# Reordering the seam between two graph-network stages, the hops and the last layer norm of a four-stage graph and expert kernel

### What is the reference?

```python
x = x + L0_gnn(layernorm(x))   # 4 hops: gnn += segment_sum(norm * tanh(x_i @ Wi + x_j @ Wj + bg) * x_j)
x = x + L0_ffn(layernorm(x))   # dense 1024x1024, plus a gated low-rank part (gate: top 1 of 4)
x = x + L1_gnn(layernorm(x))   # two layers: h @ W_self + mean_of_neighbours(h) @ W_neigh + b
x = x + L1_ffn(layernorm(x))   # 8 experts, each takes its top 313 nodes; gelu MLP, gated scatter-add
```

### What does the change do?

At the seam from B to C the statistics of the second pair of tiles (`stats_n(1)`) come after the last steps of B, `done_n` comes earlier, and the load `ahead(0)` is issued one step sooner. In the hops the split of `ffnW` takes two chunks in each hop; the evictions of `new_features` run one tile ahead of the low parts; the copy of `prow` lies inside `new_features`; TensorE does two tiles ahead of the columns instead of one; the reciprocal of `dinv_row` is done in four pieces. In stage D ScalarE makes the float16 part straight from `cr`, GpSimd makes `cy`, and the coefficients have three instructions fewer.

```diff
@@ -116,11 +116,14 @@
         stats(r + 2), tr(r + 1, 1), ln(r + 2, 0), work(r + 1, 0)
     tr(last, 0), ln(last, 1), work(last - 1, 1)
     stats_n(0), tr(last, 1), ln_n(0, 0), work(last, 0)
-    tr_n(0, 0), ln_n(0, 1), work(last, 1)
-    stats_n(1), tr_n(0, 1), ln_n(1, 0), done_n()
-    for step, lag in steps:
-        if lag == 1:
-            step(last, 1)
+    tr_n(0, 0), ln_n(0, 1), work(last, 1), done_n()
+    ends = [step for step, lag in steps if lag == 1]
+    for step in ends[:-1]:
+        step(last, 1)
+    tr_n(0, 1)
+    for step in ends[-1:]:
+        step(last, 1)
+    stats_n(1), ln_n(1, 0)
 
 
 def staged_on(loop, stats, tr, ln, work, per=0):
@@ -169,7 +172,7 @@
     with loop(0, 2) as r:
         load(r + 3, 0), store(r, 1), again(r + 1, 0)
         load(r + 3, 1), store(r + 1, 0), again(r + 1, 1)
-    store(2, 1), again(3, 0), store(3, 0), again(3, 1), ahead(0), store(3, 1), again(4, 0), ahead(1)
+    store(2, 1), again(3, 0), ahead(0), store(3, 0), again(3, 1), store(3, 1), again(4, 0), ahead(1)
     store(4, 0), again(4, 1), store(4, 1)
 
 
@@ -516,7 +519,7 @@
             step.link(v.bn_aggr(mv[:, 1, :], bstat[:, 1]))
             ln_coefficients(v, step, L, mv, lnv)
 
-        def ln_coefficients(v, step, L, mv, lnv):
+        def ln_coefficients(v, step, L, mv, lnv, single=False):
             ve, z, z2 = lnv[:, 0, :], lnv[:, 3, :], lnv[:, 4, :]
             step.link(v.tensor_scalar(ve, mv[:, :, 1], EPS, None, ALU.add))
 
@@ -524,8 +527,11 @@
             step.link(v.tensor_scalar(z.bitcast(I32), z.bitcast(I32), -1.0, float(0x5F3759DF), ALU.mult, ALU.add))
             c_ = 1.0
             for _ in range(3):
-                step.link(v.tensor_tensor(z2, z, z, ALU.mult))
-                step.link(v.tensor_tensor(z2, z2, ve, ALU.mult))
+                if single:
+                    step.link(v.scalar_tensor_tensor(z2, z, ve, z, ALU.mult, ALU.mult))
+                else:
+                    step.link(v.tensor_tensor(z2, z, z, ALU.mult))
+                    step.link(v.tensor_tensor(z2, z2, ve, ALU.mult))
                 step.link(v.scalar_tensor_tensor(z, z2, -3.0 * c_ * c_, z, ALU.add, ALU.mult))
                 c_ *= -2.0 * c_ * c_
             v.tensor_scalar(lnv[:, 1, :], z, SA / c_, None, ALU.mult)
@@ -535,15 +541,14 @@
             v.wait_ge(L.hi, L.m + 2 * i + j + 1)
             v.tensor_tensor(lo, y[:, j % y.shape[1], :], hi, ALU.subtract).then_inc(L.lo, 1)
 
-        def ln_scalar(s, L, i, j, xt, y, hi, free=none, each=False):
+        def ln_scalar(s, L, i, j, xt, y, hi):
             t = 2 * i + j
-            s.wait_ge(L.aff, L.r + (t if each else i) + 1)
+            s.wait_ge(L.aff, L.r + i + 1)
             yt = y[:, j % y.shape[1], :]
             if y.shape[1] == 1:
                 s.wait_ge(L.lo, L.m + t)
             s.activation(yt, xt[:, j, :], ACT.Identity, scale=lnv[:, 1, j:j + 1], bias=lnv[:, 2, j:j + 1]).then_inc(L.y, 1)
             s.wait_ge(L.y, L.n + t + 1)
-            free(i, j)
             s.activation(hi, yt, ACT.Copy).then_inc(L.hi, 1)
 
         def transposes(pe, L, i, j, hi, lo, bank=0):
@@ -633,7 +638,7 @@
 
             uses = [0, 0]
 
-            def convert(src, n, width, hi, lo, done, buf):
+            def convert(src, n, width, hi, lo, done, buf, turn=None):
 
                 def load(c, j):
                     g.dma_start(buf[:, j, 0:width], src(c)).then_inc(s_stage[j], 16)
@@ -650,9 +655,13 @@
                 u0 = list(uses)
                 load(0, 0), load(1, 1)
                 with step.loop(0, n // 2 - 1, 6) as r:
+                    if turn:
+                        turn(r)
                     for j in range(2):
                         split(2 * r + j, j, r + 1 + u0[j])
                         load(2 * r + 2 + j, j)
+                if turn:
+                    turn(n // 2 - 1)
                 for j in range(2):
                     split(n - 2 + j, j, n // 2 + u0[j])
                     uses[j] += n // 2
@@ -690,11 +699,18 @@
                 v = w.rearrange("(c p) n -> c p n", p=P)
                 return lambda c: v[c] if isinstance(c, int) else v[bass.ds(c, 1)].rearrange("o p n -> (o p) n")
 
-            def whole(w, dst, done, buf=stage):
-                convert(slices(w), KT, 1024, lambda c: tile_of(dst[:, 0], c), lambda c: tile_of(dst[:, 1], c), done, buf)
+            def whole(w, dst, done, buf=stage, turn=None):
+                convert(slices(w), KT, 1024, lambda c: tile_of(dst[:, 0], c), lambda c: tile_of(dst[:, 1], c), done, buf, turn)
+
+            def hop_turn(r):
+                if isinstance(r, int):
+                    g.wait_ge(s_hlo, NT * (2 * HOPS - 1) + 2)
+                else:
+                    g.wait_ge(s_abc, r + 2)
+                    g.sem_inc(s_tick, 1)
 
             g.wait_ge(s_hlo, 2 * NT + 2)
-            whole(a["ffnW"], wa, s_wf)
+            whole(a["ffnW"], wa, s_wf, turn=hop_turn)
             g.wait_ge(s_bcc, 1)
             for j in range(2):
                 g.wait_ge(s_xg[j], 16 * (NT // 2))
@@ -725,6 +741,14 @@
             whole(a["wn1"], wa, s_wn1)
             with g.Fori(0, NT // 2) as r:
                 for j in range(2):
+                    g.wait_ge(D_.aff, D_.r + 2 * r + j + 1)
+                    g.sem_inc(s_tick, 1)
+                    g.wait_ge(D_.lo, D_.m + 2 * r + j)
+                    g.sem_inc(s_tick, 1)
+                    g.tensor_scalar(cy[:, 0, :], cr[:, j, :], lnv[:, 1, j:j + 1], lnv[:, 2, j:j + 1],
+                                    ALU.mult, ALU.add).then_inc(D_.y, 1)
+                    g.wait_ge(D_.y, D_.n + 2 * r + j + 1)
+                    g.sem_inc(s_tick, 1)
                     ln_low(g, D_, r, j, cy, dyh[:, j, 0, :], dyh[:, j, 1, :])
 
 
@@ -920,6 +944,8 @@
                 sp.sem_inc(s_tick, 1)
                 sp.wait_ge(D_.y, D_.n + 2 * i + j + 1)
                 sp.sem_inc(s_tick, 1)
+                sp.wait_ge(D_.hi, D_.m + 2 * i + j + 1)
+                sp.sem_inc(s_tick, 1)
                 sp.dma_start(cr[:, j, :], rows(self_d, 2 * i + 2 + j)).then_inc(s_N_res[1][j], 16)
 
             store_out(0, 0)
@@ -1118,14 +1144,14 @@
                 pe.sem_inc(s_tick, 1)
                 chain()
                 sources(k, 1, 0)
-                tile_hop(k, 1, 0, 0, k % 2)
+                with pe.Fori(0, 2) as d:
+                    tile_hop(k, 1, 0, d, k % 2)
                 pe.wait_ge(s_prow, k + 1)
                 for t in range(3):
                     ins = pe.matmul(ps[0:TP, 6, 32 * t:32 * t + 32], prow[:, t * P:t * P + TP],
                                     sel[:].rearrange("p q n -> p (q n)"), start=True, stop=True)
                 ins.then_inc(s_cols, 1)
-                with pe.Fori(1, 3) as d:
-                    tile_hop(k, 1, 0, d, k % 2)
+                tile_hop(k, 1, 0, 2, k % 2)
                 pe.wait_ge(s_abc, k + 2)
                 broadcast_a()
                 with pe.Fori(3, 5) as d:
@@ -1564,16 +1590,19 @@
                 s.wait_ge(s_dl, t + 1)
                 s.activation(rtmp[:, j, 24:32], rtmp[:, j, 8:16], ACT.Exp, scale=UNSCALE, bias=rtmp[:, j, 17:18]).then_inc(s_dex, 1)
 
-            def h_stored(i, j):
+            def ln_d(i, j):
+                s.wait_ge(D_.aff, D_.r + 2 * i + j + 1)
                 if not (isinstance(i, int) and i == 0):
                     s.wait_ge(s_h[j], 16 * i)
+                s.activation(dyh[:, j, 0, :], cr[:, j, :], ACT.Identity, scale=lnv[:, 1, j:j + 1],
+                             bias=lnv[:, 2, j:j + 1]).then_inc(D_.hi, 1)
 
             def first_high():
                 s.wait_ge(s_wld[0], 16)
                 s.activation(w1b[:, 0, 0, :], w_st0[:], ACT.Copy, scale=SW).then_inc(s_whi, 1)
 
             chained(lambda a_, b_, _: s.Fori(a_, b_), [
-                (lambda i, j: ln_scalar(s, D_, i, j, cr, cy, dyh[:, j, 0, :], h_stored, each=True), 0),
+                (ln_d, 0),
                 (lambda i, j: evacuate(s, copy16, D_, i, j, 0, dyT[:, j, 0, :, 0:TP]), 1), (route, 2)], early=first_high)
 
 
@@ -1798,17 +1827,29 @@
                                         ALU.subtract).then_inc(s_hlo, 1)
 
             def new_features(k, h, ring, split=True):
-                for d in range(5):
+
+                def evict(d):
                     t = 5 * h + d
                     v.wait_ge(s_half, 10 * k + t + 6)
                     v.scalar_tensor_tensor(gn[:, t, :], ps[0:TP, d, :], dsc[:, t:t + 1], gn[:, t, :],
                                            ALU.mult, ALU.add).then_inc(s_gev, 1)
+
+                def low(d):
+                    t = 5 * h + d
+                    v.wait_ge(s_ghi, 10 * (k + 1) + t + 1)
+                    return v.scalar_tensor_tensor(tile_of(gp2[:, 1], ring * NT + t), gn[:, t, :], dis16[:, t:t + 1],
+                                                  tile_of(gp2[:, 0], ring * NT + t), ALU.mult, ALU.subtract)
+
+                evict(0)
+                for d in range(1, 5):
+                    evict(d)
```

(23 more changed lines are left out.)

### What did one profiled run look like?

The page is one execution under the profiler, slowest core; times in us unless marked ns, Lnnn a source line. Parts: engine busy times, 40 slices in busy tenths (PEclk is TensorE's granted clock), DMA queues, the critical chain, the costliest instruction groups (busy, mean ns, idle before and its releaser), DMA issues.

```text
span 1720.0 us, 30722 instructions
## 1 busy us (share of the span) xinstructions
PE 1515.6 (88%) x9054; PEld 813.7 (47%) x9054; DVE 918.1 (53%) x2102; ACT 632.5 (37%) x858; POOL 386.2 (22%) x355
## 2 busy tenths in 40 slices
PE   5788767799999998789999998999988925999996
PEld 4344334344445454344445444444544524766764
DVE  5766585857577886544142222223326665556542
ACT  3767763446444544222011221001122222555541
POOL 4446205400000110270260004400001111233222
PEclk9889878899999999899999998999999955999998
DMA  6000002000034332441310112321023433767853
GB/s 233 13 20 26 8 0 74 25 0 0 0 124 154 111 134 86 135 143 65 111 60 1 49 49 99 134 98 37 0 99 110 146 145 110 219 197 218 255 139 51
DMA packets 55685, 158.16 MB, mean 92 GB/s; under 512 B 6980, under 2 KB 8467, under 8 KB 55608
## 3 DMA queue, kind: packets, MB, share of 16 engines
q1 hardware_dynamic: 43704, 115.57, 18.9%
q0 software_dynamic: 11904, 41.62, 9.6%
HBM read 115.39 MB, written 41.78 MB: 91 GB/s over the span
## 4 chain that ended last, share of the span: by engine, by line
PE 47%; issue 26%; DVE 13%; ACT 6%; POOL 3%; DMA 2%; ACTq 1%; DVEq 1%; SPq 0%; POOLq 0%
PE ps L1159 12%; PE ps L1346 7%; PE ps L1330 6%; PE ps L1230 5%; PE ps L1075 2%; PE ps L1076 2%; PE ps L1077 2%; PE ps L996 2%; PE ps L556 2%; DVE hm L1790 2%; ACT th L1450 2%; DVE gn L1804 1%; PE ps L1318 1%; DVE bstat L512 1%; POOL wa L647 1%
## 5 line engine op out<-in xcount | busy, mean ns | idle before, releaser
L1159 PE MATMUL ps<-wa,tb 128*128 128x512 f16 x960 | 214.3, 384 | 6.9 <-DVEq L2083 5.2
L1230 PE MATMUL ps<-adj,nm 128*128 128x512 f16 (+1 forms) x960 | 178.5, 345 | 2.9 <-DVEq L2042 1.6
L1075 PE MATMUL ps<-gp,hop 128*128 (+1 forms) x400 | 154.4, 386 | 29.7 <-DVE hop L1795 18.6
L1076 PE MATMUL ps<-gp,hop 128*128 (+1 forms) x400 | 154.0, 385 | 0.0
L1077 PE MATMUL ps<-gp,hop 128*128 (+1 forms) x400 | 153.9, 385 | 0.0
L1159 PEld LDWEIGHTS ps<-wa,tb 128*128 (+1 forms) x960 | 93.8, 99 | 119.6 <-issue 10.9
L1230 PEld LDWEIGHTS ps<-adj,nm 128*128 x960 | 93.4, 97 | 88.4 <-issue 4.4
L1547 ACT ACTIVATE tb<-cx 128x512 f32 (+1 forms) x48 | 26.8, 559 | 282.5 <-DVE cx L2032 282.5
L1346 PE MATMUL ps<-wa,hT 128*105 128x512 f16 x576 | 126.8, 379 | 1.7 <-issue 1.7
L1159 PE MATMUL ps<-wb,hop 128*128 128x512 f16 x480 | 109.2, 389 | 0.0
L1159 PE MATMUL ps<-wa,hop 128*128 128x512 f16 x480 | 106.6, 383 | 2.9 <-DVEq L1969 2.9
(11 more groups left out here) (349 smaller groups left out, 2474.2 us busy)
## 6 DMA issues: line engine op xcount, KB each, us to landing
w_st<-in_ew SPq DMA_DIRECT2D x16, 2048.0 KB, 11.1
self_d<-cr SPq DMA_DIRECT2D x20, 512.0 KB, 2.9
cr<-self_d SPq DMA_DIRECT2D x20, 512.0 KB, 4.4
stage<-in_wn POOLq DMA_DIRECT2D x16, 512.0 KB, 3.9
x_d<-cr SPq DMA_DIRECT2D x10, 512.0 KB, 3.5
cx<-x_d SPq DMA_DIRECT2D x10, 512.0 KB, 4.1
cr<-x_d SPq DMA_DIRECT2D x10, 512.0 KB, 3.9
out<-cr SPq DMA_DIRECT2D x10, 512.0 KB, 2.7
```

Source lines behind the costliest of these rows:

```text
L1075: pe.matmul(acc, wh, gh, start=(s_ == 0), stop=False, skip_group_check=True)
L1076: pe.matmul(acc, wh, gl, start=False, stop=False, skip_group_check=True)
L1159: ins = pe.matmul(ps[:, b + c, :], lhs(part, k), w[:, w_, k, c * 512:(c + 1) * 512], start=(k == 0 and part == 0 and w_ == 0), stop=(last ...
L1230: ins = pe.matmul(ps[:, 6 + j, 0:w_], nm[:, part, s_, bass.ds(f * P, P)], adj[:, s_, CC * c:CC * c + w_], start=(s_ == 0 and part == 0), s ...
```

### What were the times without the change?

| what | before |
|---|---|
| device time, median of three runs | 1720.75 us (1716.56 to 1721.64) |
| the profiled execution | 1721.65 us, span 1720.0 us |
| PE busy | 1515.6 us (88%) |
| DVE busy | 918.1 us (53%) |
| ACT busy | 632.5 us (37%) |
| POOL busy | 386.2 us (22%) |
| PE granted clock, mean of the span | 0.94 |

### Did it help?

The kernel now needs 2.4% less time.

The changed kernel takes 1677.63 us (median of four runs, 1676.59 to 1678.36), the kernel before, with one more run beside it, 1719.78 us: a ratio of 0.9756 with a 95% interval of 0.9739 to 0.9773. It is 42 us faster; 34.5 us were forecast.

A forecast was written before the change was run, and what follows sets the result against it. TensorE was taken to bound the touched stages, at 88% of the span, so its own waits count. Hops 17.5, seam 14.5 and stage D 2.5 us sum to 34.5 us: 1720.75 to 1686 us, range 1674 to 1702.

The forecast's parts named there:

- Hops: 17.5 us forecast: In the hops, TensorE's waits for second-half edge weights (5.1 us), prow (6.4) and gn (11.1) shrink: 22.6 less 5, 17.5 us.
- nearly binds: In the hops, 5 us of 22.6 stay: VectorE is nearly limiting next half; each hop carries two chunks and a reciprocal piece.
- Seam: 14.5 us forecast: From B to C, both zT waits (15.5 us) go: 8.7 by the earlier load, 6.8 by later statistics; less 1 us.
- the 1 us set aside for the delayed statistics: At the B to C seam, second statistics end later, about when C's first product is done; 1 us taken off.
- Expert stage: 2.5 us forecast: In D, the chain to dyh loses a 1.06 us pass and three 0.2 us steps at two waits (13.6 us): 2.5 us.
- The rival that did not come: Split makes TensorE wait 11.1 us in three hops, delayed statistics return the whole seam: 1729 us; chance of slower 0.03.

### Why was the prediction right, and which terms were off?

**What made the kernel faster.** The main cause is the hops: 28.4 of the 45.0 us between the two profiled executions. The largest part of it is the pacing of the weight split on GpSimd, two chunks at a time instead of all eight in one go. With the split put back in one go the kernel took 1695.6 us instead of 1677.6 us, TensorE waited 14.9 us for the features of the next hop, and pairs of VectorE's instructions that build the edge weights took 3.0 to 4.3 us beside GpSimd where they take 1.56 us alone. The reciprocal put back in one piece cost 8.4 us, the late copy of the gate's columns, with the old order of evictions and TensorE's old place for the columns, 11.0 us, the old seam 8.1 us and the old layer norm of the expert stage 4.7 us, each to about 4 us, so the last of them is only just clear of noise. All five parts of the change pay, and the forecast named each of them with the wait that it ends. Together they come to 49.7 us where the whole gave 42 us, which is within the noise of five such differences, so nothing can be read from the excess.

**Hops: 17.5 us forecast, 28.4 us measured.** The mechanism was right, the size was not, for two reasons. First, of the waits for the second half of the edge weights, for the gate's columns and for the features, which came to 22.6 us, 5 us were left standing for VectorE, which "nearly binds"; TensorE did wait for it, three times, but for only 1.7 us in all. Secondly, the forecast counted only the idle time. TensorE also does its matmuls faster when the waits are gone: the stretches from 262 us on in the kernel before, around those waits, ran at a granted clock of 0.74, 0.77 and 0.66 (windows of the kernel before; the granted clock is the third number from the end):

```profile
262.00:275.00 13.00, 7.89 (x89) 4.15 (x88) 9.14 (x13) 6.43 (x9) 3.02 (x4) 0.74 0.23 81
275.00:290.00 15.00, 11.13 (x42) 5.20 (x41) 6.43 (x16) 1.56 (x3) 12.40 (x10) 0.77 0.22 71
...
320.00:335.00 15.00, 6.98 (x24) 2.86 (x25) 11.36 (x13) 5.37 (x8) 2.90 (x2) 0.66 0.00 0
```

In the kernel after the first two of these stretches of time are at full clock throughout:

```profile
262.00:275.00 13.00, 13.00 (x129) 6.74 (x127) 7.12 (x18) 2.38 (x4) 0.00 (x0) 1.00 0.22 80
275.00:290.00 15.00, 15.00 (x81) 8.08 (x80) 11.69 (x10) 7.08 (x11) 10.34 (x8) 1.00 0.19 63
```

Over the hops that is 7.4 us of PE busy (282.1 to 274.8 us) beside 21.0 us of idle time. The clock has two levels, 1.2 and 2.4 GHz, and a clock of 0.7 in a stretch is a mix of them: in the kernel before, the matmuls behind the 3.9 us wait for the gate's columns start 0.43 us apart at first and 0.22 us apart later. The Trainium skill, TensorE: Matmul & The Clock Gate, What's actually happening, says that the clock is at its lower level behind idleness and rises once the engine has been busy; these rows agree.

What a wait cost in clock did not follow its length. With the split in one go, one wait of 14.9 us came with 1.3 us more of PE busy; with the reciprocal in one piece, one of 4.4 us came with 1.8 us; with the late copy of the gate's columns, three of 7.9 us together came with 3.6 us.

**Why the split beside the hop steps cost so much.** The two VectorE instructions of a step read two tensors in SBUF each (`adj` and `th`, `hm` and `hop`), and GpSimd's split reads and writes SBUF all the time. Paced, the first three pairs of chunks lengthen one step each, at the start of a half (2.6 to 2.7 and 3.5 us a pair), and the fourth falls beside the making of new features; TensorE's waits behind them are the 1.7 us above. The Trainium skill, SBUF — State Buffer, Who interferes with whom, states that a VectorE instruction with two SBUF inputs contends with a GpSimd instruction that reads SBUF; the trace agrees, with 1.56 us for a pair alone and 3.0 to 4.3 us beside the split.

**Seam: 14.5 us forecast, 8.9 us measured.** The forecast was that both waits for zT, the small transposed tile of stage B's low-rank part (15.5 us), would go, less 1 us. They went, to 0.8 us: the first statistics now find their load (0.23 us idle instead of 9.74 us), and the second have left the place ahead of the copy. What each of the two gave alone was not run. The step that failed is the 1 us set aside for the delayed statistics, "just about when the first product of C is done". They came later than that: TensorE waited 8.0 us for the next stage's normalized tile, and its waits for such tiles rose from 5.5 to 14.7 us in all. Half of that wait was a transfer the forecast had not looked at. The statistics now stand behind the last tile's residual sum, whose reload was queued behind the store of the tile before and held VectorE 4.26 us. With the reload issued one place sooner the wait fell from 7.99 to 3.94 us and the kernel took 1672.9 us. The other half goes, by the rows, with small steps of VectorE that run beside GpSimd's split of the next weight (one 2.09 us instead of 0.16 us); that was not tested. The clock added 3.5 us to the gain here (PE busy 164.2 to 160.7 us), so 5.4 us are idle time.

**Expert stage: 2.5 us forecast, 4.8 us measured.** The forecast took one pass of ScalarE (1.06 us) and three steps of about 0.2 us off each of two waits. That makes 3.3 us, of which it claimed 2.5 us without saying why. The waits fell by 3.6 us, from 13.6 to 10.0 us, but that this is near 3.3 us is luck, for they fell by 1.1 us (9.18 to 8.09 us) and by 2.5 us. The chain from the statistics to the low part became only 1.0 to 1.2 us shorter: the steps gave 0.4 us, since a joined one takes 0.22 us and not 0.16 us, and the pass gave 0.6 to 0.8 us, since GpSimd's own pass for `cy` (1.19 us) now lies ahead of the low part. The second of the two falls has another part, which the forecast lacked (start, us, engine, what, idle before; three rows of the kernel before, then three of the kernel after):

```profile
1291.25 10.52 PE L1159 MATMUL ps<-wa,tb 128*128 128x512 f16 x48
1295.58 1.28 DVE L2073 SCALAR_TENSOR_TENSOR cr<-ps,cr 128x512 f32<-128x512 f32 x2
1306.15 1.88 PE L556 MATMUL ps<-ident,dyh 128*128 128x128 f16 x16 [4.38 <-POOL dyh L536]
...
1250.53 10.52 PE L1185 MATMUL ps<-wa,tb 128*128 128x512 f16 x48
1253.49 1.28 DVE L2115 SCALAR_TENSOR_TENSOR cr<-ps,cr 128x512 f32<-128x512 f32 x2
1262.97 1.06 PE L561 MATMUL ps<-ident,dyh 128*128 128x128 f16 x16 [1.92 <-POOL dyh L542]
```

The residual sum `cr`, which the statistics need, now starts 2.96 us after the start of TensorE's product (first row of each three) and no longer 4.33 us after it. Ahead of it on VectorE stands the low part of an expert weight (4.43 us), which waits for ScalarE, and ScalarE gets to that weight sooner with one pass less. This is read from the rows; no run parted it from the shorter chain. With the old layer norm put back alone the lag was 4.34 us and the wait 4.38 us again. The forecast again had no term for the clock (1.2 us of PE busy).

**The sum.** 34.5 us were forecast. Between the medians it came to 42 us, between the profiled executions to 45.0 us, 42.1 us of them in the three stages: hops and expert stage were sized too small by 10.9 and 2.3 us, the seam too large by 5.6 us. The total is off by 7.6 us, less than the hops alone, because the error of the seam takes off half of theirs; that is luck.

**The rival that did not come.** Slower was to need the split exposed in three hops and the whole seam returned. In the three hops the waits for features were 0.7, 0.6 and 0.4 us; of the seam's 15.5 us some 9 us returned as a new wait.

### What carries over to other kernels?

Price a wait of TensorE at more than its length, but not in proportion to it: here 21.0 us of idle time brought 7.4 us of clock with them, while one wait of 14.9 us alone brought 1.3 us and three of 7.9 us together 3.6 us. When work is moved behind something, read what that something waits for, DMA queue included: statistics moved behind a residual sum inherited a reload, and one place on the queue was worth 5.0 us (to about 4 us). Background work on GpSimd is not free for VectorE: here it paid to ration it to where VectorE had slack, and not to start it as soon as its data was there. When a pass is taken off an engine, look at what that engine does next as well: here its next pass, sooner by 1.4 us, shortened a wait that the chain alone would have left longer.

### What did the runs show of the hardware?

Beside GpSimd's passes over 128x1024 numbers, pairs of VectorE's two-input instructions on 128x640 took 3.0 to 4.3 us instead of 1.56 us. GpSimd's passes lengthened less: the subtraction of the split took 2.3 to 2.6 us instead of 2.12 us in the hops of the kernel before. Small instructions are hit too, as read from the rows of the run with the reload issued sooner: a step on 128x2 numbers took 2.09 us instead of 0.16 us, about the length of the GpSimd pass that ran beside it (2.13 us). VectorE's evictions of features from PSUM, with one tile read from SBUF, kept their 0.74 us beside the split.
